# First combine: inverse roots of the layer norm on VectorE instead of GpSimd, rotations five tiles behind the sums instead of eight

### Which function is being tuned?

```python
x = _layernorm(x + _L0_ffn_ref(x, ...))     # top 4 experts, weighted sum, plus a shared expert
# at the start of _L1_attn_ref:
q = x @ Wq.T + bq
k = x @ Wk.T + bk
v = x @ Wv.T + bv
q = q * cos + rot_half(q) * sin
k = k * cos + rot_half(k) * sin
# the layer norm needs 1 / sqrt(var + 1e-5) for each token
```

### What was edited?

The powers leave GpSimd's queue, and with them the two semaphores `var_done` and `rs_done`. DVE computes the inverse root of a batch itself as soon as the batch's last variance is there: a first guess from the bits of the number, then three Newton steps of three operations each, every one waiting for the one ahead of it. `shift` follows at once. Rotations run five tiles behind the sums instead of eight.

```diff
 def combine0(nc, T, out_rows, pre):
-    K, RING, LAG = 4, 6, 8
+    K, RING, LAG = 4, 6, 5
...
             @block.gpsimd
             def _(pool):
-                def inverse_root(n):
-                    b = BATCHES0[n]
-                    pool.wait_ge(var_done, n + 1)
-                    pool.tensor_tensor(rs[:, b.start:b.stop], var[:, b.start:b.stop], T["half"][:, 0:len(b)],
-                                       ALU.pow).then_inc(rs_done, 1)
-
-                n = 0
                 for t in range(NT):
...
-                    if t >= BATCHES0[n][-1] + 3:
-                        inverse_root(n)
-                        n += 1
-                for m in range(n, len(BATCHES0)):
-                    inverse_root(m)
...
-                def shifts(n):
-                    b = BATCHES0[n]
-                    dve.wait_ge(rs_done, n + 1)
+                def inverse_root(b):
+                    v, r, m = var[:, b.start:b.stop], rs[:, b.start:b.stop], half_rs[:, b.start:b.stop]
+                    own.step(dve.tensor_scalar(v, mv[:, b.start:b.stop, 1], EPS, None, ALU.add))
+                    own.step(dve.tensor_scalar(bits[:, b.start:b.stop], v.bitcast(I32), 1, None, ALU.logical_shift_right))
+                    own.step(dve.tensor_scalar(r.bitcast(I32), bits[:, b.start:b.stop], -1.0, 1597463007.0, ALU.mult, ALU.add))
+                    for _ in range(3):
+                        own.step(dve.scalar_tensor_tensor(out=m, in0=r, scalar=-0.5, in1=r, op0=ALU.mult, op1=ALU.mult))
+                        own.step(dve.tensor_tensor(m, m, v, ALU.mult))
+                        own.step(dve.scalar_tensor_tensor(out=r, in0=m, scalar=1.5, in1=r, op0=ALU.add, op1=ALU.mult))
                     dve.scalar_tensor_tensor(out=shift[:, b.start:b.stop], in0=mv[:, b.start:b.stop, 0], scalar=-1.0,
-                                             in1=rs[:, b.start:b.stop], op0=ALU.mult, op1=ALU.mult).then_inc(shift_done, 1)
+                                             in1=r, op0=ALU.mult, op1=ALU.mult).then_inc(shift_done, 1)
...
-                    if done_b < len(BATCHES0) and s >= min(BATCHES0[done_b][-1] + 4, NT):
-                        shifts(done_b)
-                        done_b += 1
-                        if s >= NT:
-                            while done_b < len(BATCHES0):
-                                shifts(done_b)
-                                done_b += 1
...
                         if t in batch_end:
-                            b = BATCHES0[batch_end[t]]
-                            dve.tensor_scalar(var[:, b.start:b.stop], mv[:, b.start:b.stop, 1], EPS, None,
-                                              ALU.add).then_inc(var_done, 1)
+                            inverse_root(BATCHES0[batch_end[t]])
```

More of the change, by code:

```diff
@@ L1328, in combine0 @@
         mv = sb("mv", [P, NT, 2])
-        var, rs, shift = sb("var", [P, NT]), sb("rs", [P, NT]), sb("shift", [P, NT])
+        var, rs, half_rs, shift = (sb(nm, [P, NT]) for nm in ("var", "rs", "half_rs", "shift"))
+        bits = sb("bits", [P, NT], I32)
         xo = [sb(f"xo{i}", [P, D]) for i in range(4)]
@@ L1332, in combine0 @@
         stored = [S(f"stored{i}") for i in range(4)]
-        own_sem, bias_done, summed, var_done, rs_done = S("own"), S("bias"), S("summed"), S("var"), S("rs")
+        own_sem, bias_done, summed = S("own"), S("bias"), S("summed")
         shift_done, xo_done = S("shift"), S("xo")
@@ L1395, in split_bias @@
                                              op0=ALU.mult, op1=ALU.add).then_inc(bias_done, 1)
-                def shifts(n):
-                    b = BATCHES0[n]
-                    dve.wait_ge(rs_done, n + 1)
+                def inverse_root(b):
[7 more added lines that the diff above has]
+                        own.step(dve.scalar_tensor_tensor(out=r, in0=m, scalar=1.5, in1=r, op0=ALU.add, op1=ALU.mult))
                     dve.scalar_tensor_tensor(out=shift[:, b.start:b.stop], in0=mv[:, b.start:b.stop, 0], scalar=-1.0,
-                                             in1=rs[:, b.start:b.stop], op0=ALU.mult, op1=ALU.mult).then_inc(shift_done, 1)
-                done_b, batch_end = 0, {b[-1]: n for n, b in enumerate(BATCHES0)}
+                                             in1=r, op0=ALU.mult, op1=ALU.mult).then_inc(shift_done, 1)
+                batch_end = {b[-1]: n for n, b in enumerate(BATCHES0)}
                 n_late = QG - SHARED_EARLY
```

### What does the profiler show before the change?

The page is one execution under the profiler, slowest core; times in us unless marked ns, Lnnn a source line. Parts: engine busy times, 40 slices in busy tenths (PEclk is TensorE's granted clock), DMA queues, the critical chain, the costliest instruction groups (busy, mean ns, idle before and its releaser), DMA issues. The chain is left out here.

```text
span 1477.2 us, 24170 instructions
## 1 busy us (share of the span) xinstructions
PE 1121.0 (76%) x4579; PEld 725.7 (49%) x4580; DVE 917.3 (62%) x2440; ACT 520.7 (35%) x1277; POOL 612.6 (41%) x680
## 2 busy tenths in 40 slices
PE   7999929967899999967888879855971799999000
PEld 2434318955577787744333334422650477776000
DVE  4667636747544444418666669494769577777465
ACT  3554445424555555531222210001651444444000
POOL 0000021101455555536777353063540566664675
PEclk9999968959699999989888989977985799999555
DMA  5000030145255555553444222400561233333343
GB/s 188 1 0 0 0 116 29 59 149 184 68 160 153 160 154 154 151 207 109 121 129 122 67 61 14 130 0 18 180 203 66 64 105 103 104 105 82 99 128 121
DMA packets 118329, 150.19 MB, mean 102 GB/s; under 512 B 33692, under 2 KB 101628, under 8 KB 117260
## 3 DMA queue, kind: packets, MB, share of 16 engines
q1 hardware_dynamic: 98316, 93.95, 19.7%
q0 software_dynamic: 19968, 55.73, 14.0%
HBM read 101.83 MB, written 47.79 MB: 101 GB/s over the span
## 5 line engine op out<-in xcount | busy, mean ns | idle before, releaser
L735 POOL DMA_INDIRECT e_xg<-x_d,slot_tok x144 | 136.4, 947 | 135.9 <-DVE e_wcol L833 99.2
L772 PE MATMUL e_pH<-R,e_xT 128*128 x576 | 151.9, 387 | 7.0 <-issue 6.2
L1359 POOL DMA_INDIRECT R<-y_d,slot_of x128 | 123.7, 967 | 60.0 <-issue 37.7
L772 PEld LDWEIGHTS e_pH<-R,e_xT 128*128 128x128 f32 x576 | 99.3, 193 | 19.1 <-issue 11.4
L2686 ACT ACTIVATE e_hT<-e_pHT,be,g 128x128 f32<-128x128 f32 x160 | 64.6, 454 | 94.6 <-PE e_pHT L2651 94.6
L838 DVE TENSOR_TENSOR e_hh<-e_sg,e_pH 128x128 f32<-128x128 f32 x144 | 41.4, 287 | 86.0 <-ACT e_sg L802 86.0
L828 DVE COPY e_xT<-e_pX 128x256 f32<-128x256 f32 x144 | 61.1, 424 | 53.4 <-PE e_pX L761 52.4
L2598 POOL DMA_INDIRECT e_xg<-x_d,e_ix x80 | 80.0, 1000 | 28.3 <-POOL e_ix L2595 16.5
L427 POOL TENSOR_TENSOR mx_y_rs<-mx_y_var,half 128x32 f32<-128x32 f32 x1 | 5.4, 5434 | 206.8 <-DVE mx_y_var L418 206.8
L2642 PE MATMUL e_pH<-R,e_xT 128*128 x320 | 85.7, 391 | 7.1 <-ACT e_xT L2675 6.8
L786 PE MATMUL e_pY<-R,e_hT 128*128 x288 | 87.7, 387 | 0.2
(11 more groups left out here) (349 smaller groups left out, 2592.2 us busy)
## 6 DMA issues: line engine op xcount, KB each, us to landing
y_d<-e_yo SPq DMA_DIRECT2D x224, 128.0 KB, 1.7
R<-in_W SPq DMA_DIRECT2D x32, 256.0 KB, 2.7
x<-in_x SPq DMA_DIRECT2D x1, 4096.0 KB, 14.2
x_d<-mx_work SPq DMA_DIRECT2D x8, 512.0 KB, 3.0
x<-x_d SPq DMA_DIRECT2D x8, 512.0 KB, 8.0
R<-in_w13T SPq DMA_DIRECT2D x1, 4096.0 KB, 17.7
R<-in_rope SPq DMA_DIRECT2D x4, 1024.0 KB, 11.6
x_d<-c_xo SPq DMA_DIRECT2D x32, 128.0 KB, 2.3
```

The lines of the kernel that those rows point to most:

```text
L735: pool.indirect_dma_start(xg[t % 8][:, :], None, T["x1_d"], bass.IndirectOffsetOnAxis(ap=T["slot_tok"][:, t:t + 1], axis=0)).then_inc(x_in ...
L772: mm = pe.matmul(pH[r][:, 0:D], xT[r][:, k, :], w, start=k == 0, stop=k == KD - 1)
L1359: pool.indirect_dma_start(yg[t % RING][:, k * D:(k + 1) * D], None, T["y_d"], bass.IndirectOffsetOnAxis(ap=T["slot_of"][:, t, k:k + 1], ax ...
```

### How fast was the old version?

| what | us |
|---|---|
| median of 3 runs | 1478.41 |
| lowest, highest | 1477.9, 1479.08 |
| the profiled execution | 1479.0, span 1477.2 |
| first gather of `combine0` starts | 650.12 |
| last pair sum of `combine0` starts | 828.76 |
| last rotation of `combine0` starts | 866.44 |

### What did the forecast say?

The prediction took GpSimd's gather queue to pace the first combine, with a tail of rotations behind it. A last sum 2 us sooner plus 14 us off the tail made 16 us: 1462.4 us, between 1455 and 1471.

### Faster or slower?

Run time went down by 1.0%.

The changed kernel takes 1464.13 us, median of 4 runs (1459.99 to 1464.7), against 1478.62 us for the kernel before (1477.9 to 1479.08): ratio 0.9896, 95% interval 0.9878 to 0.9915, so 14.5 us faster. Its profiled execution took 1464.7 us, span 1462.9 us.

What follows compares the result with a forecast made beforehand.

Steps and rivals of the forecast that it cites:

- Step one: GpSimd's gather queue in the first combine: without the powers, gathers can finish about 15 us sooner.
- Step two: Root on DVE: about 13 dependent steps of 0.20 us, 2.6 us a batch, fitting in 40.8 us of idle time.
- the slower case: Root on DVE: a dependent step costs 0.5 us, DVE paces the stage, total about 1490 us; chance of slower 0.07.
- Step three: Last pair sum of the first combine: comes about 2 us sooner (8 sooner to 4 later).
- Step four: Tail behind the last pair sum: three fewer rotations save 12.7 us, with roots ready at once about 14 us.

### Why the total was right and the reason for it wrong

**The cause.** The inverse root no longer waits in GpSimd's queue, where it and the gathers held each other up. With the powers moved to DVE and nothing else changed, so that DVE took the shift at its old place, four tiles behind, the kernel took 1469.0 us against 1479.1 us. With the root taken at once behind a batch's last sum, at the old distance of eight tiles, it took 1461.0 us. With the distance of five tiles on top, which is the change itself, it took 1464.1 us. The last two differ less than their intervals are wide (0.9855 to 0.9909 and 0.9878 to 0.9915 of the time before). So moving the root gives about 10 us, taking it at once 7 to 8, and the shorter distance nothing that can be told from zero. The stage alone, in one trace of each kernel, took 217.0, 209.9, 201.6 and 204.4 us in this order.

**What sets the end of the stage.** TensorE projects the last eight tiles one behind another, and may begin when the batch of tiles 24 to 27 has its shift. From there to the last rotation the kernel before needed 41.1 us and the changed one 40.1 us. The shift came at 826.0 us before, since DVE took it only behind the sums of three more tiles, each held up by its gather (the last of them by 1.10 us at 822.3 us); in the changed kernel, behind the batch's own last sum, it came at 815.9 us. This holds while TensorE stands idle for the shift. At eight tiles with the root at once the shift came at 800.9 us, before TensorE had finished the batch ahead, and from there to the end it took 51.1 us.

**Step one, the gathers: right, a little high.** I said that they could finish about 15 us sooner without the powers. The last one started at 814.4 instead of 825.8 us, 12.9 us sooner counted from the first gather.

**Step two, the root on DVE: its price right, its fit into idle time not.** I took 0.20 us for each dependent small operation and 2.6 us for a batch; the trace has 0.20 and 2.57 us, so the slower case that I had named, 0.5 us a step, falls. (I put its total at about 1490 us; its own terms, 35 us beyond the idle time and 14 us off the tail, add up to about 1499.) The Trainium skill, "VectorE: DVE Perf Modes", section "The TRN2 errata — SBUF-src ops pay a fixed extra latency per instruction", says that many small operations pay a fixed cost each. By that rule, the trace agrees: the product of the Newton steps takes 160 ns for one column and 162 ns for four. I had also said that this work fits into DVE's 40.8 us of idle time. That part failed: with the root left out altogether the kernel took 1445.9 us, so the root on DVE still costs 18.3 of its about 28 us.

**Step three, the last sum: missed.** I expected it 2 us sooner, and it came 3.6 us later, counted from the first gather. At five tiles DVE runs into projections that are not done: ahead of the last sum it waits 12.9 us for them, where I had put "a little". With eight tiles it waits for none there, and the last sum came 15.3 us sooner than with five, counted from the first gather.

**Step four, the tail: the size was near, the reason was wrong.** I forecast 14 us off the tail, 12.7 of them for three rotations fewer behind the last sum, and only "a little more" for the root at once. The tail lost 16.2 us (38.4 to 22.2 us). Yet a tail counted from the last sum is no measure here: at eight tiles it is 34.6 us long and the kernel is no slower. DVE's rotations in the tail do not set the pace. They wait for TensorE's projections, 16.6 us in seven waits in the kernel before, and from the shift of tiles 24 to 27 on there are eight projections at either distance. Five tiles behind moves waiting time from TensorE to DVE and from behind the last sum to ahead of it. I divided the tail by its rotations, 4.2 us each, and took each for a cost of its own; the trace of the kernel before shows seven of the eight waiting for TensorE.

**That the total was hit was luck.** The errors offset each other: the distance, which I thought worth 12.7 us, gave nothing; the root at once, which I had at next to nothing, gave 7 to 8 us; and moving the powers, for which I had left 2 us, gave 10 us.

**What the queue costs.** With powers put back in GpSimd's queue that wait for their batch and whose results nobody uses, the kernel took 1474.2 us, 10.1 us more than the changed one. With the same number of powers that wait for nothing it took 1463.2 us, although they fill 11.4 us of the queue. So the waiting is what makes them costly. And with the powers left on GpSimd but the distance and the shift shortened, it took 1477.3 us against 1478.3 us: DVE stood 35.0 us for powers behind gathers and GpSimd 19.1 us for variances. In the old kernel, whose sums waited 40.8 us for gathers, how its cost divides between occupied queue and waiting was not tried.

**Left open.** With the powers moved alone the stage lost 7.1 us in the trace and the time 10.1 us. Of the 14.3 us by which the span of the profiled executions fell, the stage holds 12.6; 1.4 us were lost ahead of it and 3.1 gained behind it. Ahead and behind, the profiled runs of all kernels, which compute the same there, differ by up to 2.6 and 7.2 us, so I read nothing into those.

### What carries over to other kernels?

Before crediting a shorter tail to fewer steps in it, look at what each step waits for: where they wait for another engine's chain, the end moves only with the start of that chain. A small operation that waits for another engine's result doesn't belong in a queue that feeds that engine: here its waiting, not its duration, cost the time. And an input that comes sooner than the next engine can take it gains nothing more. A longer and a shorter lag between two engines that share two buffers can be equally fast, as here, where the longer holds up the producer and the shorter the consumer.

### What did the runs show of the hardware?

In the middle of the stage TensorE's granted clock was higher where its gaps were shorter. Busy time of the engines in a stretch of 20 us (PE, PEld, DVE, ACT, POOL, then granted clock, DMA share, GB/s), the kernel before first, then the changed one, then that with eight tiles and the root at once:

```profile
740.00:760.00 20.00, 17.01 (x48) 7.62 (x48) 13.38 (x36) 4.81 (x12) 15.66 (x16) 0.91 0.42 125
```

```profile
740.00:760.00 20.00, 16.42 (x53) 7.75 (x52) 19.11 (x62) 5.70 (x14) 15.12 (x17) 1.00 0.44 132
```

```profile
740.00:760.00 20.00, 17.55 (x56) 8.10 (x57) 19.42 (x55) 6.62 (x17) 15.12 (x17) 1.00 0.48 142
```

The matmuls of the query and key projections took 740 ns each in the kernel before, 686 ns in the changed one, and 638 ns with eight tiles and the root at once; over 128 of them, the last is 13 us less summed matmul time than before. In the kernel before, TensorE stood 26.5 us over the stage for normalized tiles, in the changed one 15.9, in the last 10.6; the granted clock over the stage was 0.87, 0.89 and 0.93. The order doesn't hold for every run: with powers that wait in GpSimd's queue the gaps were 19.9 us and the clock 0.85. In the kernel before, behind a gap of 3.15 us ahead of tile 8, the four matmuls of its projection took 3.38 us at a granted clock of 0.58, so mostly at the level of 1.2 GHz; those of the three tiles ahead of the gap took 1.98 us each, at 2.4 GHz. The Trainium skill, "TensorE: Matmul & The Clock Gate", section "Part 1: The HAM clock gate (the "warmup" mystery)", says that the clock is set by how busy the array has been recently. By that rule, the trace agrees: the two kernels with shorter gaps show the full clock in this stretch and the kernel before 0.91. How much of the 7 to 8 us of the immediate root is this clock and how much the earlier start was not separated; TensorE's busy time in the stage fell by 9.0 us with it (169.8 to 160.9) for the same 480 matmuls, so the clock may be a large part.
